# Four graph layers on eight cores: GpSimd splits the second half of w1 before the residual step, and TensorE gets six more warm-up products

## The chip, the cores and the metric

One Trainium2 chip runs the program on 8 of its cores. Each core computes 2 of the 16 graphs and no core talks to another. A time is the device time in microseconds (us) of the slowest core. Each core has TensorE (PE, the matrix products; PEld is its weight load), VectorE (DVE), ScalarE (ACT), GpSimd (POOL), SyncE (SP, which only issues DMAs here), the on-chip memory SBUF and the accumulator memory PSUM.

## The reference

x is (16, 512, 256), adj is (16, 512, 512) with entries 0 and 1, and four layers run one after the other on the same adj:

```python
x = L0(x, adj)   # layer norm, 8-head attention with bias 0.1*adj where adj > 0, wo, residual, layer norm, MLP 256-1024-256 (w1, gelu, w2)
x = L1(x, adj)   # 8-head masked attention, wo, residual, layer norm
x = L2(x, adj)   # 1-head masked attention over 256 channels, wo, residual, layer norm
x = L3(x)        # for each label d in 1..4: mean of x over the neighbours with adj == d; linear, relu;
                 # GRU-like gates (ri, rh, zi, zh, ni, nh), blend with x, layer norm
```

In layer 0, the residual is `x1 = residual + (out @ wo + bo)` and the MLP is `x1 + gelu(n2 @ w1 + b1) @ w2 + b2`.

## The kernel before

Everything is one program with five instruction queues. The order of the steps on each queue is written out by hand in the table ORDERS: a step is `kind.index@stage`, and stages 0 and 1 are layer 0 of the core's graph 0 and graph 1, stages 2 and 3 are layer 1 of the two graphs (layer 2 of graph 0 also carries @2), and the steps that begin with `end_` are layer 2 of graph 1 and layer 3 of both graphs (there @0 and @1 are the graphs). Engines wait for one another only by semaphores; each engine runs its own list strictly in order.

Float32 products are made of three products of high and low parts (`product`, L317 to L319): a weight w is split into `hi = round(w)` and `lo = w - hi`. The first weights are split by ACT and DVE. w1 and w2 of layer 0 are split by GpSimd in the steps mlpw.0 to mlpw.3, each half a matrix: a CAST (L837) and a subtraction, TENSOR_TENSOR (L839), on 128 x 1024 elements. mlpw.0 and mlpw.1 are the halves of w1; both wait for the same DMA of w1. The MLP's first products, the steps `up`, wait for both (`mlp_split` at 4).

GpSimd's step res.0@0 (L814) adds bo to the residual x of graph 0, in place, also 128 x 1024. It waits for the DMA of the bias rows (`rows_loaded`) and for the first layer norm. The DVE step x1.0@0 (L1531) waits for it.

In layer 0 the attention of a graph ends so: DVE multiplies by the reciprocal sums (`scale`, L1521), ACT makes the high part (`mixhi`, L1292), DVE the low part (`mixlo`, L1525), which reads two tensors in SBUF, and TensorE multiplies by wo:

```python
elif k == "mixlo":
    mix_hi.wait(dve, g, i + 1)
    dve.scalar_tensor_tensor(out=mixT[:, 1, i], in0=raw[:, i], scalar=..., in1=mixT[:, 0, i].bitcast(F32), ...)
elif k == "project":
    mix_hi.wait(pe, g, GROUPS)
    mix_lo.wait(pe, g, GROUPS)
```

The row step of a score tile on DVE (`row`, L1502) reads the scores in PSUM and the bias in SBUF and writes to SBUF.

Late in the program TensorE goes from layer 1 to the rest: it computes the first map products of graph 0 (map.0@2 to map.3@2), turns graph 1's x (end_turnx.0@1 and end_turnx.1@1, L1103, eight 128 x 128 transposes, which wait for the DVE step that finishes that x, L1554), and then the first label products (end_label.0@0, L1195 to L1199, which wait for the low parts of the maps, L1667). "Warm-up products" are products of the identity with itself whose result nobody reads (steps `warm`, L918); WARM lists how many each step issues.

Of the kernel before, what the change touches and what calls it, by code (L numbers as in the profile page):

```python
# [28 lines left out]
GRAPHS = 2  # L29
P = 128  # L30
# [16 lines left out]
TILES = HEADS * NT  # L47
# [1 line left out]
STACKED = 16 * 4  # L49
SCORES = 3  # L50
PROBS = 4
WARM = (14, 0, 3, 5, 8, 5, 8)
RING = 2
QUADS = 3
EARLY = 3
# [15 lines left out]
def steps_of(orders, engine):  # L71

    for step in orders[engine].split():
# [41 lines left out]
            score2.3@2 turn2.1@2 score.26@3 turn.22@3 mix.3@3 mix2.0@2 turn.23@3 score.27@3 score.28@3 score.29@3  # L115
            turn2.2@2 turn.24@3 turn.25@3 score.30@3 mix2.1@2 turn.26@3 score.31@3 turn2.3@2 mix2.2@2 turn.27@3
            mix.4@3 turn.28@3 turn.29@3 mix2.3@2 turn.30@3 turn.31@3 spread.0@3 mix.5@3 mix.6@3 mix.7@3 spread.1@3
            turnout.0@2 warm.6@2 turnout.1@2 project.0@3 project.1@3 map.0@2 map.1@2 map.2@2 map.3@2 end_turnx.0@1
            end_turnx.1@1 end_label.0@0 end_label.1@0 end_query.0@1 end_label.2@0 end_query.1@1 end_value.0@1
            end_label.3@0 end_score.0@1 end_value.1@1 end_score.1@1 end_score.2@1 end_label.4@0 end_label.5@0  # L120
            end_label.6@0 end_label.7@0 end_turn.0@1 end_score.3@1 end_map.4@0 end_turn.1@1 end_mix.0@1 end_map.5@0
            end_turn.2@1 end_mix.1@1 end_map.6@0 end_turn.3@1 end_mix.2@1 end_map.7@0 end_mix.3@1 end_label.8@0
# [96 lines left out]
            end_centre.1@1 end_norm3.1@1  # L219
        """,  # L220
        "pool": """
            ident.0@0 rstd1.0@0 rstd1.1@0 rstd1.0@1 rstd1.1@1 mlpw.0@0 res.0@0 mlpw.1@0 rstd2.0@0 addb2.0@0
            nextsplit.0@2 mlpw.2@0 hi.0@0 hi.1@0 hi.2@0 hi.3@0 nextsplit.1@2 mlpw.3@0 nextsplit.2@2 res.0@1 hi.4@0
            hi.5@0 hi.6@0 hi.7@0 rstd2.0@1 addb2.0@1 hi.0@1 hi.1@1 hi.2@1 hi.3@1 hi.4@1 hi.5@1 hi.6@1 hi.7@1
            thirdsplit.0@2 thirdsplit.1@2 res.0@2 thirdsplit.2@2 thirdsplit.3@2 nextsplit.3@2 rstd2.0@2
# [145 lines left out]
def program(nc, shared, a, out, w, w_next, w_third, w3, orders):  # L371

    name = "all"
    with ExitStack() as ctx:
# [13 lines left out]
        ident, power, xres, no_edge, bias = shared.ident, shared.power, shared.xres, shared.no_edge, shared.bias  # L388
# [60 lines left out]
        score_bank = ctx.enter_context(nc.psum_tensor(f"{name}_score_bank", [P, SCORES, N], F32))  # L449
        turn_bank = ctx.enter_context(nc.psum_tensor(f"{name}_turn_bank", [P, 2, N], F32))  # L450
        mix_bank = ctx.enter_context(nc.psum_tensor(f"{name}_mix_bank", [P, 1, N], F32))
# [19 lines left out]
        scores, biased, probs, turned = ph.sem("scores"), ph.sem("biased"), ph.sem("probs"), ph.sem("turned")  # L471
# [48 lines left out]
        end_query = [[shared.halves[1 + 2 * c][h].rearrange("p c m -> p (c m)") for c in range(CT)] for h in range(2)]  # L520
        end_value = [shared.value0, end_value1[:]]
# [176 lines left out]
        with nc.Block(no_gpsimd_drain=True) as block:  # L698
# [203 lines left out]
            def _(pe):  # L902
# [5 lines left out]
                for k, i, g in steps_of(orders, "pe"):  # L908
                    s, n = g % GRAPHS, TILES * g + i
                    if k == "warm":  # L910


                        if i == 0:
                            pe.wait_ge(made, 3)
                        elif g:
                            pe.wait_ge(mix_raw, GROUPS * 2 * GRAPHS)
                        for _ in range(WARM[i]):
                            pe.matmul(mix_bank[:, 0, 0:P], ident[:], ident[:], start=True, stop=True)  # L918
                    elif k == "score":
                        b, q, h = place(i, g)  # L920
                        if q == 0:
# [1 line left out]
                        if n >= SCORES:  # L923
                            pe.wait_ge(biased, n + 1 - SCORES)
                        pe.matmul(score_bank[:, n % SCORES], stack[b][:, 0, h, q * P:(q + 1) * P], stack[b][:, 1, h],  # L925
                                  start=True, stop=True).then_inc(scores, 1)
# [8 lines left out]
                    elif k == "mix":  # L935
# [8 lines left out]
                        for t in range(NT):  # L944
                            for h in range(GH):
# [3 lines left out]
                                               start=t == 0, stop=t == NT - 1)  # L949
# [228 lines left out]
                    elif k == "end_label":  # L1178
# [13 lines left out]
                        for b in range(NT):  # L1192
                            near = end_mask[g][:, d % 2, b, m * P:(m + 1) * P]
                            if b:
                                pe.matmul(end_bank[g][:, m, 0:D], near, end_mapped_lo[g][:, b, d % 2], start=False, stop=False)  # L1195
                            mm = pe.matmul(end_bank[g][:, m, 0:D + 2], near, end_mapped_hi[g][:, b, d % 2],  # L1196
                                           start=b == 0, stop=b == NT - 1)
# [12 lines left out]
                    elif k == "end_gate":  # L1210
                        i, n = divmod(i, 4)
# [648 lines left out]
```

## Time and profile before

| what | value |
|---|---|
| median of 3 runs | 397.25 us (396.56 to 398.67) |
| profiled execution: span of the slowest core | 395.3 us |
| spans of the eight cores | 390.6 to 395.3 us |
| PE busy, slowest core | 374.7 us (95%) |
| DVE / ACT / POOL busy | 303.4 us (77%) / 251.1 us (64%) / 92.4 us (23%) |
| chain that ended last, by engine | PE 80%, DVE 6%, issue 4%, SPq 3%, DMA 3%, ACT 2%, POOL 1% |

The profiled execution is one execution of its own. Its whole time is not among the three runs; the part of it that the trace shows is its span, 395.3 us, which lies 1.95 us below the median. Busy time is a sum over the whole span: it doesn't say which wait ends last at a given place. PEclk is the granted clock of TensorE as a share of full speed (2.4 GHz): 1.00 is that level, 0.50 is 1.2 GHz, and a value between them is a stretch with some of each. A time in a row counts from the core's own first instruction.

### The profile page before, as it was taken

Reading aid. Unit: us, or ns where it says so; the run is one execution under the profiler, and the core shown is the slowest. Engines: PE = TensorE matmul, PEld = TensorE weight load, DVE = VectorE, ACT = ScalarE, POOL = GpSimd, SP = SyncE. Lnnn points to the kernel's source line nnn. Section 1 sums busy time; section 2 is a strip of 40 time slices with the busy share of each in tenths; the row PEclk is TensorE's granted clock in tenths of the full one; section 3 lists DMA queues with packets and bytes.
Section 4 is the critical chain, followed back from the end, with each engine's and each line's share of the span. In section 5 each row is a group of like instructions: output and inputs, shape, how many; then the busy total and the mean of one; then the engine's idle time right before and its main releaser. Section 6 shows DMA issues by size and latency. Waiting matters only on the chain.

```text
span 395.3 us, 9187 instructions; the slowest of 8 cores (390.6 to 395.3 us)
## 1 busy us (share of the span) xinstructions
PE 374.7 (95%) x3300; PEld 327.8 (83%) x3300; DVE 303.4 (77%) x714; ACT 251.1 (64%) x516; POOL 92.4 (23%) x103
## 2 busy tenths in 40 slices
PE   8889999799999999999999999999899999999991
PEld 7769788787988888989879888997799888889990
DVE  4979999897667696667878968988786886355785
ACT  3889999697778588985789778954233143121330
POOL 2100113267810032029200430011660100101231
PEclk9999999899999999999999999999999999999996
DMA  7779877910000783023276720113100000000011
GB/s 205 207 166 218 196 157 206 227 26 2 2 2 0 157 198 73 2 34 156 57 160 172 175 108 0 34 52 144 71 0 2 1 2 2 0 0 2 2 54 53
DMA packets 16044, 32.86 MB, mean 83 GB/s; under 512 B 2816, under 2 KB 2816, under 8 KB 15488
## 3 DMA queue, kind: packets, MB, share of 16 engines
q1 hardware_dynamic: 16000, 32.28, 32.2%
q8 instruction: 27, 0.44, 0.5%
q14 instruction: 17, 0.14, 0.1%
HBM read 14.44 MB, written 1.05 MB: 39 GB/s over the span
## 4 chain that ended last, share of the span: by engine, by line
PE 80%; DVE 6%; issue 4%; SPq 3%; DMA 3%; ACT 2%; POOL 1%; DVEq 0%; ACTq 0%
PE all_turn_bank L932 13%; PE all_dense L317 9%; PE all_dense L319 8%; PE all_dense L318 8%; PE all_score_bank L925 7%; PE all_mix_bank L946 7%; PE all_bank L317 5%; PE all_bank L318 5%; PE all_bank L319 5%; PE all_bank L1196 4%; SPq L748 3%; PE all_bank L1195 3%; DMA all_stack<-shared_parts 2%; PE all_dense L905 1%; PE all_bank L1199 1%
## 5 line engine op out<-in xcount | busy, mean ns | idle before, releaser
L1256 ACT ACTIVATE all_prob<-all_prob,all_low 128x512 f32<-128x512 f32 x128 | 91.5, 718 | 10.5 <-DVE all_low L1502 9.8
L932 PE MATMUL all_turn_bank<-shared_ident,all_prob 128*128 128x128 f32 x512 | 73.7, 275 | 0.6 <-ACT all_probT L1262 0.4
L932 PEld LDWEIGHTS all_turn_bank<-shared_ident,all_prob 128*128 128x128 f32 x512 | 59.8, 141 | 11.5 <-issue 3.6
L925 PE MATMUL all_score_bank<-all_stack 128*128 128x512 f32 x128 | 51.2, 447 | 1.9 <-DMA all_stack<-shared_parts 1.9
L1502 DVE CUSTOM_DVE_ANT_0 all_prob<-all_score_bank,shared_bias_arrived 128x512 f32<-128x512 f32 x64 | 42.5, 684 | 7.6 <-PE all_turn_bank L932 4.8
L1262 ACT ACTIVATE all_probT<-all_turn_bank 128x512 f32<-128x512 f32 x73 | 41.9, 590 | 8.3 <-PE all_turn_bank L932 8.1
L1502 DVE CUSTOM_DVE_ANT_0 all_prob<-all_score_bank,shared_no_edge 128x512 f32<-128x512 f32 x64 | 42.6, 683 | 2.4 <-PE all_score_bank L925 2.0
L1510 DVE COPY all_probT<-all_turn_bank 128x512 f32<-128x512 f32 x55 | 37.2, 683 | 3.0 <-PE all_turn_bank L932 2.9
L946 PE MATMUL all_mix_bank<-all_probT,all_value 128*32 128x128 f32 x1024 | 33.2, 275 | 0.0
L946 PEld LDWEIGHTS all_mix_bank<-all_probT,all_value 128*32 128x32 f32 x1024 | 26.4, 110 | 5.5 <-issue 5.1
L925 PEld LDWEIGHTS all_score_bank<-all_stack 128*128 128x128 f32 x128 | 21.9, 191 | 5.9 <-DMA all_stack<-shared_parts 2.6
L1256 ACT ACTIVATION_READ_ACCUMULATOR all_prob<-all_prob,all_low 128x1 f32 x128 | 24.6, 192 | 0.0
L788 POOL TENSOR_SCALAR all_veps<-all_mean_var 128x2 f32<-128x2 f32 (+1 forms) x8 | 1.5, 193 | 88.5 <-DVE all_mean_var L1476 88.3
L317 PE MATMUL all_dense<-shared_w2h,all_hidden 128*128 128x256 f32 x64 | 18.5, 288 | 0.0
L1572 DVE TENSOR_TENSOR all_hidden<-shared_gelu,all_hidden 128x512 fp32r<-128x512 f32 x16 | 11.9, 756 | 8.2 <-POOL all_hidden L866 8.1
L318 PE MATMUL all_dense<-shared_w2h,all_hidden 128*128 128x256 f32 x64 | 18.0, 281 | 0.0
L319 PE MATMUL all_dense<-shared_w2l,all_hidden 128*128 128x256 f32 x64 | 18.0, 281 | 0.0
L866 POOL CAST all_hidden<-shared_gelu 128x512 fp32r<-128x512 f32 x16 | 9.9, 624 | 27.5 <-ACT shared_gelu L1327 18.5
L1196 PE MATMUL all_bank<-shared_feats,all_stack 128*128 128x258 f32 x64 | 15.3, 286 | 0.5 <-DVE shared_bias L1667 0.4
L1327 ACT ACTIVATE shared_gelu<-all_dense,shared_columns 128x512 f32<-128x512 f32 x16 | 10.7, 688 | 7.4 <-PE all_dense L319 7.4
L1196 PE MATMUL all_bank<-all_mapped_hi,all_end_probT 128*128 128x258 f32 x64 | 15.2, 284 | 0.0
L317 PE MATMUL all_dense<-shared_feats,all_wqkh 128*128 128x512 f32 x32 | 13.4, 418 | 1.5 <-DVE shared_feats L1568 1.2
(376 smaller groups left out, 1067.5 us busy)
## 6 DMA issues: line engine op xcount, KB each, us to landing
all_stack<-shared_parts SPq DMA_DIRECT2D x64, 128.0 KB, 2.4
all_stack<-shared_adj SPq DMA_DIRECT2D x48, 128.0 KB, 3.5
all_stack<-all_hidden SPq DMA_DIRECT2D x16, 128.0 KB, 4.6
shared_xres<-x SPq DMA_DIRECT2D x4, 256.0 KB, 5.3
shared_adj_arrived<-adj SPq DMA_DIRECT2D x2, 512.0 KB, 8.3
shared_gelu<-adj SPq DMA_DIRECT2D x2, 512.0 KB, 8.2
shared_w1l_arrived<-L_gnn_w SPq DMA_DIRECT2D x1, 1024.0 KB, 7.3
shared_w2l_arrived<-L_gnn_w SPq DMA_DIRECT2D x1, 1024.0 KB, 9.6
```

Source lines behind the costliest of these rows:

```text
L317: pe.matmul(out, lh, rh, start=first, stop=False)
L318: pe.matmul(out, ll, rh, start=False, stop=False)
L319: return pe.matmul(out, lh, rl, start=False, stop=last)
L925: pe.matmul(score_bank[:, n % SCORES], stack[b][:, 0, h, q * P:(q + 1) * P], stack[b][:, 1, h], start=True, stop=True).then_inc(scores, 1)
L932: mm = pe.transpose(turn_bank[:, n % 2, b * P:(b + 1) * P], prob[:, n % PROBS, b * P:(b + 1) * P], ident[:])
L946: mm = pe.matmul(mix_bank[HD * h:HD * (h + 1), 0, q * P:(q + 1) * P], value[s][:, t, HD * (GH * b + h):HD * (GH * b + h + 1)], probT[:, qu ...
L1196: mm = pe.matmul(end_bank[g][:, m, 0:D + 2], near, end_mapped_hi[g][:, b, d % 2], start=b == 0, stop=b == NT - 1)
L1256: act.activation(prob[:, n % PROBS], prob[:, n % PROBS], ACT.Exp, bias=low[s][:, column(i, g):column(i, g) + 1], scale=-1.0, accum_out=tot ...
L1262: act.activation(probT[:, slot(i, g)[0], slot(i, g)[1]], turn_bank[:, n % 2], ACT.Copy)\
L1502: dve.tensor_tensor_reduce(prob[:, n % PROBS], score_bank[:, n % SCORES], (bias if g < GRAPHS else no_edge)[s][:, q], -HEAD_SCALE, 3e38, A ...
L1510: dve.tensor_copy(probT[:, slot(i, g)[0], slot(i, g)[1]], turn_bank[:, n % 2]).then_inc(copied[n % 2], 1)
L1572: dve.tensor_tensor(hidden[:, 1, i % 4], gelu[:, i % 4], hidden[:, 0, i % 4].bitcast(F32), ALU.subtract).then_inc(hid_lo.of(g), 1)
```

## The change

Two edits. In GpSimd's list, mlpw.1 moves ahead of res.0@0. In TensorE's list, warm.7@2 (5 products) goes in behind map.3@2, and warm.8@2 (1 product) between end_turnx.1@1 and the first label product. The new warm-up products wait until all row steps have read the scores (`biased`) and write to score_bank instead of mix_bank.

```diff
-WARM = (14, 0, 3, 5, 8, 5, 8)
+WARM = (14, 0, 3, 5, 8, 5, 8, 5, 1)
...
-            turnout.0@2 warm.6@2 turnout.1@2 project.0@3 project.1@3 map.0@2 map.1@2 map.2@2 map.3@2 end_turnx.0@1
-            end_turnx.1@1 end_label.0@0 end_label.1@0 end_query.0@1 end_label.2@0 end_query.1@1 end_value.0@1
+            turnout.0@2 warm.6@2 turnout.1@2 project.0@3 project.1@3 map.0@2 map.1@2 map.2@2 map.3@2 warm.7@2
+            end_turnx.0@1 end_turnx.1@1 warm.8@2 end_label.0@0 end_label.1@0 end_query.0@1 end_label.2@0 end_query.1@1 end_value.0@1
...
-            ident.0@0 rstd1.0@0 rstd1.1@0 rstd1.0@1 rstd1.1@1 mlpw.0@0 res.0@0 mlpw.1@0 rstd2.0@0 addb2.0@0
+            ident.0@0 rstd1.0@0 rstd1.1@0 rstd1.0@1 rstd1.1@1 mlpw.0@0 mlpw.1@0 res.0@0 rstd2.0@0 addb2.0@0
...
                         if i == 0:
                             pe.wait_ge(made, 3)
-                        elif g:
+                        elif i == 6:
                             pe.wait_ge(mix_raw, GROUPS * 2 * GRAPHS)
+                        elif i > 6:
+                            pe.wait_ge(biased, TILES * 2 * GRAPHS)
                         for _ in range(WARM[i]):
-                            pe.matmul(mix_bank[:, 0, 0:P], ident[:], ident[:], start=True, stop=True)
+                            pe.matmul(score_bank[:, 0, 0:P] if i > 6 else mix_bank[:, 0, 0:P], ident[:], ident[:], start=True, stop=True)
```

GpSimd's list around the two halves of w1 (shared_w1h and shared_w1l), before:

```order
L837 CAST shared_w1h<-shared_w1l_arrived 128x1024
L839 TENSOR_TENSOR shared_w1l<-shared_w1l_arrived,shared_w1h 128x1024
L814 TENSOR_TENSOR shared_xres<-shared_xres,all_rows 128x1024
L837 CAST shared_w1h<-shared_w1l_arrived 128x1024
L839 TENSOR_TENSOR shared_w1l<-shared_w1l_arrived,shared_w1h 128x1024
```

And after:

```order
L837 CAST shared_w1h<-shared_w1l_arrived 128x1024
L839 TENSOR_TENSOR shared_w1l<-shared_w1l_arrived,shared_w1h 128x1024
L837 CAST shared_w1h<-shared_w1l_arrived 128x1024
L839 TENSOR_TENSOR shared_w1l<-shared_w1l_arrived,shared_w1h 128x1024
L814 TENSOR_TENSOR shared_xres<-shared_xres,all_rows 128x1024
```

The residual step has gone behind the second half of w1; nothing else on GpSimd moves.

TensorE's list at the end of the maps (all_dense from shared_parts) and the start of the label products, before:

```order
L317 MATMUL all_dense<-shared_parts,shared_w2h 128x512
L318 MATMUL all_dense<-shared_parts,shared_w2h 128x512
L319 MATMUL all_dense<-shared_parts,shared_w2h 128x512
L1103 MATMUL all_bank<-shared_ident,shared_xres 128x128 x8
L1196 MATMUL all_bank<-shared_feats,all_stack 128x258
```

And after:

```order
L317 MATMUL all_dense<-shared_parts,shared_w2h 128x512
L318 MATMUL all_dense<-shared_parts,shared_w2h 128x512
L319 MATMUL all_dense<-shared_parts,shared_w2h 128x512
L920 MATMUL all_score_bank<-shared_ident 128x128 x5
L1105 MATMUL all_bank<-shared_ident,shared_xres 128x128 x8
L920 MATMUL all_score_bank<-shared_ident 128x128
L1198 MATMUL all_bank<-shared_feats,all_stack 128x258
```

Five products stand ahead of the eight transposes and one behind them. The new code lines move every later line of the kernel by two.

## Rows read from the trace of the kernel before

**Rows 1.** Spans and granted clock of all cores.
```profile
core 0: 395.3 us, clock 0.986
core 1: 391.2 us, clock 0.994
core 2: 393.5 us, clock 0.994
core 3: 391.5 us, clock 0.993
core 4: 394.9 us, clock 0.986
core 5: 390.6 us, clock 0.992
core 6: 392.9 us, clock 0.992
core 7: 393.3 us, clock 0.986
```

**Rows 2.** Timeline, DVE, L1525, cores 0, 1, 2, 4, 6 (start us, us).
```profile
69.80 3.38 DVE L1525 SCALAR_TENSOR_TENSOR all_hidden<-all_raw,shared_columns,all_hidden 128x512 fp32r<-128x512 f32 x2
70.07 1.41 DVE L1525 SCALAR_TENSOR_TENSOR all_hidden<-all_raw,shared_columns,all_hidden 128x512 fp32r<-128x512 f32 x2
70.85 2.64 DVE L1525 SCALAR_TENSOR_TENSOR all_hidden<-all_raw,shared_columns,all_hidden 128x512 fp32r<-128x512 f32 x2
70.81 2.38 DVE L1525 SCALAR_TENSOR_TENSOR all_hidden<-all_raw,shared_columns,all_hidden 128x512 fp32r<-128x512 f32 x2
69.26 3.43 DVE L1525 SCALAR_TENSOR_TENSOR all_hidden<-all_raw,shared_columns,all_hidden 128x512 fp32r<-128x512 f32 x2
```

**Rows 3.** Timeline, POOL, core 0, 48 to 72 us.
```profile
48.69 2.39 POOL L839 TENSOR_TENSOR shared_w1l<-shared_w1l_arrived,shared_w1h 128x1024 fp32r<-128x1024 f32 x1
66.12 2.41 POOL L814 TENSOR_TENSOR shared_xres<-shared_xres,all_rows 128x1024 f32<-128x1024 f32 x1 [15.05 <-DMA all_rows<-rows]
68.46 1.06 POOL L837 CAST shared_w1h<-shared_w1l_arrived 128x1024 fp32r<-128x1024 f32 x1
69.60 2.37 POOL L839 TENSOR_TENSOR shared_w1l<-shared_w1l_arrived,shared_w1h 128x1024 fp32r<-128x1024 f32 x1
```

**Rows 4.** Timeline, POOL, core 1, second half of w1.
```profile
67.23 2.38 POOL L839 TENSOR_TENSOR shared_w1l<-shared_w1l_arrived,shared_w1h 128x1024 fp32r<-128x1024 f32 x1
```

**Rows 5.** Chain that ended last, core 0 (start us, us, what).
```profile
71.52 1.77 issue
```

**Rows 6.** Windows, core 0: PE, PEld, DVE, ACT, POOL busy; PEclk, DMA, GB/s.
```profile
75.00:80.00 5.00, 5.00 (x32) 4.62 (x32) 3.61 (x12) 3.39 (x9) 0.00 (x0) 0.76 1.01 218
```

**Rows 7.** Timeline, PE, first turn of graph 1, cores 0, 1, 2, 4, 6, 7.
```profile
278.42 1.09 PE L1103 MATMUL all_bank<-shared_ident,shared_xres 128*128 128x128 f32 x8 [1.24 <-DVE shared_xres L1554]
274.37 1.09 PE L1103 MATMUL all_bank<-shared_ident,shared_xres 128*128 128x128 f32 x8 [1.24 <-DVE shared_xres L1554]
276.84 1.09 PE L1103 MATMUL all_bank<-shared_ident,shared_xres 128*128 128x128 f32 x8 [1.21 <-DVE shared_xres L1554]
276.17 1.09 PE L1103 MATMUL all_bank<-shared_ident,shared_xres 128*128 128x128 f32 x8 [1.21 <-DVE shared_xres L1554]
276.01 1.09 PE L1103 MATMUL all_bank<-shared_ident,shared_xres 128*128 128x128 f32 x8 [1.23 <-DVE shared_xres L1554]
274.59 1.09 PE L1103 MATMUL all_bank<-shared_ident,shared_xres 128*128 128x128 f32 x8 [1.24 <-DVE shared_xres L1554]
```

**Rows 8.** Windows, core 4, 278 to 280 us.
```profile
278.00:280.00 2.00, 2.00 (x11) 2.00 (x10) 2.00 (x3) 0.01 (x1) 2.00 (x2) 0.50 0.00 0
```

**Rows 9.** Timeline, PE, core 0: older products (L918), first label product (L1196).
```profile
265.02 1.95 PE L918 MATMUL all_mix_bank<-shared_ident 128*128 128x128 f32 x16
279.92 0.36 PE L1196 MATMUL all_bank<-shared_feats,all_stack 128*128 128x258 f32 x1 [0.41 <-DVE shared_bias L1667]
```

**Rows 10.** Timeline, DVE, core 0, one row step at 49 us.
```profile
49.21 0.69 DVE L1502 CUSTOM_DVE_ANT_0 all_prob<-all_score_bank,shared_bias_arrived 128x512 f32<-128x512 f32 x1
```

## The prediction

> **What bounds the kernel now.** I read the view of the cores first, since the time is that of the slowest. The spans fall into groups [rows 1]: cores 1, 3 and 5 end at 390.6 to 391.5 us, cores 0 and 4 at 395.3 and 394.9, cores 2, 6 and 7 at 392.9 to 393.5. All compute the same amount, so something costs some cores 2 to 4 us and spares others. Cores 4, 7 and 0 also have the lowest mean clock, 0.986 against 0.992 to 0.994. Then I read the chain of waits of the slowest core, which is TensorE nearly throughout (80% of the span): wherever TensorE stands still, the end moves. One long stop in it has no releaser in the view: 1.77 us at 71.52 [rows 5]. In the code, TensorE stands there before project.0@0, which waits for the low parts mixlo.
>
> The timelines of DVE and GpSimd beside that stop explain it. The two mixlo instructions took 1.41 us together on core 1, but 3.38 on core 0, 2.64 on core 2, 2.38 on core 4 and 3.43 on core 6 [rows 2]. On core 0 GpSimd's subtraction for the second half of w1 ran from 69.60 to 71.97 [rows 3], and the mixlo pair was started at 69.80 and done at 73.18. That is 71.97 and somewhat less than 1.41 behind it, so the first instruction got its data when GpSimd was through. On core 1 the same subtraction ended at 69.61 [rows 4], before mixlo began at 70.07, and nothing was stretched. That subtraction and the CAST before it (1.06 us) had been ready since w1 arrived; they stood behind the residual step, which waited 15.05 us for its bias rows [rows 3].
>
> Behind the stop, core 0 runs at a mean clock of 0.76 from 75 to 80 us [rows 6], so TensorE was at its lower level (1.2 GHz) for about half of those 5 us, which cost about 1.2 us.
>
> The second place is the passage from the maps to the label products. TensorE is idle for 1.21 to 1.24 us before the turn of graph 1 on all six cores shown [rows 7] and for 0.41 us before the first label product [rows 9]. From that turn to the end core 0 takes 395.3 - 278.42 = 116.9 us, core 1 116.8, core 2 116.7, core 6 116.9, but core 4 takes 118.7 and core 7 118.7 [rows 1, 7]. Core 4's clock stands at 0.50 just then, from 278 to 280 us [rows 8]. So on two of eight cores the clock fell to 1.2 GHz there, and it cost 1.9 us each.
>
> **Part 1, the order on GpSimd.** mlpw.1 adds no instruction. It now starts when mlpw.0 ends, at 48.69 + 2.39 = 51.08 on core 0, and takes 1.06 + 2.39 plus two issue gaps, until about 54.6. The residual step finds GpSimd free, starts when its rows land (66.12) and ends at 68.53 as before, 1.27 us ahead of mixlo. So x1, which needs it, is no later, and `up` gets its weights earlier. From 68.53 on GpSimd has no work until the second layer norm.
>
> The gain per core I take from distances instead of adding pieces. From the start of mixlo to the turn of graph 1 the cores need [rows 2, 7]:
> - core 1 (not stretched): 274.37 - 70.07 = 204.30
> - core 0: 278.42 - 69.80 = 208.62, which is 4.3 more, of which stretch 3.38 - 1.41 = 1.97
> - core 2: 276.84 - 70.85 = 205.99, 1.7 more, stretch 1.23
> - core 4: 276.17 - 70.81 = 205.36, 1.1 more, stretch 0.97
> - core 6: 276.01 - 69.26 = 206.75, 2.4 more, stretch 2.02
>
> A stretch arrives whole 200 us later, and with it a little more (0.1 to 0.5 us; on core 0 the clock's 1.2 and about 1.1 that I can't place). I expect each core at 204.3.
>
> What mlpw.1 does in its new place, 51.1 to 54.6, the trace doesn't show. From below it costs nothing: the first half's subtraction ran from 48.69 to 51.08, and the row step beside it at 49.21 took 0.69 us [rows 3, 10]; DVE has only row steps, copies out of PSUM and parts made from PSUM in the new window. From above it holds DVE for its whole 3.45 us. I take nothing, since the row is of the same pair of instructions, and keep the other end as a rival. A gain below nothing is excluded: no one waits for w1 then.
>
> **Part 2, six products.** Sixteen such products took 1.95 us [rows 9], 0.12 each, so five take 0.6 us. They start behind map.3 and lie in the idle 1.24 us before the turn; the sixth takes 0.12 of the idle 0.41. Their own wait, for all row steps of layer 1, is long over, since TensorE has turned those tiles before. Behind them in the queue stand the turn and the label products, which wait for DVE (L1554, L1667) anyway. Cost: 0; without that cover 0.7. Their worth is what the fall of the clock cost, 1.9 us on a core that has one. Idle time goes from 1.24 + 0.41 to about 0.6 + 0.3. The nearest row to that smaller gap is the clock on cores 0, 1, 2 and 6, which stayed up even with the full gap. So I take the fall as gone, with 0 as the other end.
>
> The Trainium skill ("TensorE: Matmul & The Clock Gate", section "Why this matters for your kernels") wants idle stretches avoided that are longer than either gap here; by it the products would change nothing, and the sum would lose its second term. The trace disagrees: core 4's clock was at 0.50 within 2 us of a gap of 1.21 us [rows 7, 8]. That outcome is the first rival below.
>
> **The sum.** Expected ends: core 0 395.3 - 4.3 = 391.0; core 1 391.2; core 2 393.5 - 1.7 = 391.8; core 3 391.5; core 4 394.9 - 1.1 - 1.9 = 391.9; core 5 390.6; core 6 392.9 - 2.4 = 390.5; core 7 393.3 - 1.9 = 391.4. The slowest is then 391.9, which is 3.4 below 395.3. Neither edit does it alone: without the first core 0 stays at 395.3, without the second core 4 stays at 393.8. The profiled span lies 1.95 us below the median of the runs; with the same distance the time is 391.9 + 1.95 = 393.9, and I say 394.0.
>
> **Rivals.**
> - *The products don't hold the clock.* For it: two falls on eight cores look like chance, and two idle pieces are left. Against: a third of the idle time is filled or more. One late core falls: 391.9 + 1.9 = 393.8, so 395.7.
> - *The residual step takes the place of the subtraction.* It is the same kind of instruction, 2.41 us, and ends only 1.27 us before mixlo on core 0 [rows 2, 3]. If the bias rows land more than that later, it stretches mixlo and also delays x1. Two us later: 0.7 of stretch, 2 at most, plus the clock's 1.2 on a bad core: 392.6 to 395, so 394.6 to 397, middle 395.8. The Trainium skill ("SBUF — State Buffer", section "Who interferes with whom") says that a DVE instruction with two SBUF inputs and a GpSimd instruction that reads SBUF take the shared port pair one after the other. By that the residual step would hold mixlo just as the subtraction did; the stretched rows agree with it.
> - *The stretch is not GpSimd's doing* (DMA traffic, say, which is heavy there: 218 GB/s [rows 6]). Then the first edit changes nothing and core 0 stays: 397.2. Against it: the stretch ends with the subtraction, and core 1 has none.
> - *Slower: mlpw.1 holds DVE in its new place.* If row steps do wait there, 3.45 us are lost on every core in a stretch where TensorE is fed by DVE, and a gap of that size brings the lower clock as at 71.52, 1.2 us more [rows 5, 6]. 391.9 + 3.45 + 1.2 = 396.6, so 398.5. It is slower as soon as the loss is over the 3.4 gained. The row at 49.21 speaks against it.
>
> **How the numbers follow.** Forecast 0.65; products without effect 0.15; residual step in the way 0.10; stretch of another cause 0.05; slower 0.05. Half a per cent, 2.0 us, is about what a measurement of this kernel tells from no change: 395.3 and 399.2 are the bounds. The forecast is all faster but for chance landings (0.63 of 0.65); of the products' rival a third (0.05), since the fallen core need not be a late one; of the residual step's 0.05. That gives faster 0.73, within 0.22; slower, from the last case and noise, 0.05. The range: the forecast's cores end within 391.3 to 392.6, which with 1.95 and the scatter of the runs shown gives 392.4 to 395.2; the first two rivals have their middles at 395.7 and 395.8 and reach it to 396.4, and some 2 in 10 are left outside.
>
> **What would show it.** Right: both w1 halves on GpSimd before 56 us; the two mixlo instructions at 1.4 us on every core; no stop of TensorE before project.0@0 and clock 1.00 from 70 to 80 us on all cores; 204.3 us from mixlo to the turn; five products in the gap, the turn still released by DVE; 116.8 us from the turn to the end on all cores. Wrong: row steps above 0.7 us between 51 and 55; a mixlo pair over 1.5 us beside the residual step; a clock of 0.5 behind the first label products in spite of the six.

## The result, and the profile after

The changed kernel takes 394.36 us (median of 15 runs, 393.62 to 397.14). The kernel before, run beside it, takes 396.56 us (median of 15). The ratio is 0.9959, 95% interval 0.9940 to 0.9977: 0.4% faster. The prediction's 394.0 us is 0.4 us off. But the forecast was made against a median of 397.25, and the kernel before turned out at 396.56 in 15 runs, so the gain is 1.6 to 2.2 us where 3.3 was forecast. By the ratio it lies just inside the 0.5% that the prediction called no change, to which it gave 0.22; by the bound of 395.3 us that stands there it counts as faster. (One run of before at 427 us was disturbed, with cores at a lower clock, and is left out of the ratio; such runs are left out of the numbers below.)

The view of the cores of the changed kernel stands against [rows 1]:

```profile
core 0: 391.2 us, clock 0.993
core 1: 391.0 us, clock 0.990
core 2: 391.7 us, clock 0.994
core 3: 391.7 us, clock 0.992
core 4: 391.1 us, clock 0.991
core 5: 390.1 us, clock 0.994
core 6: 390.3 us, clock 0.993
core 7: 391.4 us, clock 0.992
```

The groups are gone. All eight cores end within 1.6 us, where 4.7 us lay between them before, and the slowest is at 391.7 (forecast: 391.9). No mean clock is at 0.986 any more.

GpSimd's timeline on core 0, against [rows 3]:

```profile
49.83 1.04 POOL L837 CAST shared_w1h<-shared_w1l_arrived 128x1024 fp32r<-128x1024 f32 x1
50.95 2.40 POOL L839 TENSOR_TENSOR shared_w1l<-shared_w1l_arrived,shared_w1h 128x1024 fp32r<-128x1024 f32 x1
66.10 2.40 POOL L814 TENSOR_TENSOR shared_xres<-shared_xres,all_rows 128x1024 f32<-128x1024 f32 x1 [12.75 <-DMA all_rows<-rows]
```

And DVE's timeline on core 0: two instructions beside the second half of w1, and the mixlo pair, against [rows 10] and [rows 2]:

```profile
51.31 0.68 DVE L1504 CUSTOM_DVE_ANT_0 all_prob<-all_score_bank,shared_bias_arrived 128x512 f32<-128x512 f32 x1
51.92 0.75 DVE L1603 SCALAR_TENSOR_TENSOR shared_adj<-all_dense,shared_columns,shared_adj 128x512 fp32r<-128x512 f32 x1
...
69.33 1.41 DVE L1527 SCALAR_TENSOR_TENSOR all_hidden<-all_raw,shared_columns,all_hidden 128x512 fp32r<-128x512 f32 x2
```

The second half of w1 is split by 53.35 and holds up nothing: the row step and the parts step beside it take their usual 0.68 and 0.75 us, although each reads one tensor in SBUF (the other is in PSUM). The mixlo pair takes 1.41 us, on all eight cores, and TensorE no longer stops ahead of project.0@0 on any of them.

TensorE's granted clock on core 0 around the old stop (windows with busy times by engine, then the clock, third from the end), against 0.76 in [rows 6]:

```profile
70.00:75.00 5.00, 4.82 (x40) 4.73 (x41) 5.00 (x16) 5.00 (x14) 0.00 (x0) 1.00 1.05 209
75.00:80.00 5.00, 5.00 (x62) 4.04 (x61) 4.97 (x16) 4.05 (x10) 1.60 (x3) 1.00 0.91 207
```

The passage to the label products: the last map product of the kernel before on core 0, then TensorE's timeline of core 3 in the changed kernel, against [rows 7, 9]:

```profile
276.80 0.39 PE L319 MATMUL all_dense<-shared_parts,shared_w2h 128*128 128x512 f32 x1
...
273.25 0.39 PE L319 MATMUL all_dense<-shared_parts,shared_w2h 128*128 128x512 f32 x1
273.48 1.27 PE L920 MATMUL all_score_bank<-shared_ident 128*128 128x128 f32 x10
274.86 1.09 PE L1105 MATMUL all_bank<-shared_ident,shared_xres 128*128 128x128 f32 x8
275.78 0.39 PE L920 MATMUL all_score_bank<-shared_ident 128*128 128x128 f32 x2
276.36 0.36 PE L1198 MATMUL all_bank<-shared_feats,all_stack 128*128 128x258 f32 x1 [0.19 <-issue]
```

The idle 1.24 us before the turn have disappeared: five products are 10 records, 1.27 us. The turn starts 1.61 us behind the last map product (274.86 - 273.25), where it was 1.62 (278.42 - 276.80), and 1.50 us ahead of the first label product, as before (279.92 - 278.42). So the products cost nothing. They end where DVE would have released the turn, and no wait for DVE is left in front of it. One view of one execution, then, agrees with the prediction nearly to the tenth. The runs don't, and the experiments had to tell why.

### The profile page after: what moved, and what is told of

Same layout as the page of the kernel before. It is cut to its first block, busy times and chain, and to the rows that moved or that the text cites. A ratio compares the mean times of both kernels' runs of the same rounds, so it can differ in the third digit from the quotient of the medians.

```text
span 391.4 us, 9211 instructions; the slowest of 8 cores (390.1 to 391.7 us)
## 1 busy us (share of the span) xinstructions
PE 373.8 (96%) x3312; PEld 327.7 (84%) x3312; DVE 300.8 (77%) x714; ACT 250.8 (64%) x516; POOL 92.2 (24%) x103
## 4 chain that ended last, share of the span: by engine, by line
PE 85%; DVE 4%; DMA 3%; issue 3%; ACT 2%; SPq 1%; POOL 0%; DVEq 0%; ACTq 0%
PE all_turn_bank L934 15%; PE all_dense L317 9%; PE all_dense L319 9%; PE all_dense L318 9%; PE all_score_bank L927 8%; PE all_mix_bank L948 8%; PE all_bank L317 5%; PE all_bank L318 5%; PE all_bank L319 5%; PE all_bank L1198 4%; PE all_bank L1197 3%; DMA shared_adj_arrived<-adj 2%; PE all_dense L905 1%; DMA all_stack<-shared_parts 1%; PE all_bank L1201 1%
```

## The experiments

Beside ratios, two numbers are used that come from the spans and clocks which every run lists for its eight cores: the mean over the runs of the slowest core's span, and the share of all cores with a mean clock under 0.989. They tell more of a scatter over cores than one profiled execution. By the scatter of the runs, such a mean span is good to about 0.2 us for the kernel before and 0.1 to 0.5 us for the others (standard errors, my estimate).

**Each edit alone.** Both halves and the whole on one chip. The order alone is the kernel before with

```diff
-mlpw.0@0 res.0@0 mlpw.1@0 rstd2.0@0
+mlpw.0@0 mlpw.1@0 res.0@0 rstd2.0@0
```

> Only the first edit: mlpw.1 ahead of res.0 on GpSimd; TensorE as before. Theory (two separate causes): the two mixlo instructions take 1.4 us on all eight cores, no stop of TensorE before project.0 of graph 0, but the clock may still fall behind the turn of graph 1 (two of eight cores before, 1.9 us each), so the time lies between before and the changed kernel: 394.5 to 396, by the sum of the prediction 395.7. Rival (the products do all the work): as before, 396.6. Rival (the order does all): as the changed kernel, 394.4, and no fall of the clock beside the maps.

The products alone are the changed kernel with that line turned back.

> Only the second edit: six warm-up products; GpSimd as before. Theory: some cores keep a mixlo pair of 2.3 to 3.4 us, where the bias rows land at about 66 us, and the clock stays at 1.00 from the maps to the label products on all cores. Time 395.5 to 396.6, since the slowest core is mostly one with a stretched pair. Rival (products do all): 394.4.

> The changed kernel again beside its two halves on the same chip. Theory: 394.4 and a ratio of 0.994 to 0.998 to the kernel before; faster than either half alone by 0.5 to 1.5 us. If one half alone is as fast, the other edit does nothing. Spans of single cores over 393.5 us in some runs show what scatter is left.

| kernel | median us | ratio to before (95%) | slowest core, mean | cores under 0.989 |
|---|---|---|---|---|
| before (33 runs) | 396.2 | | 394.05 | 0.24 |
| order alone | 396.2 | 0.9991 (0.9958 to 1.0023) | 394.15 | 0.23 |
| products alone | 395.3 | 0.9984 (0.9957 to 1.0011) | 393.77 | 0.14 |
| both | 394.7 | 0.9961 (0.9934 to 0.9987) | 393.08 | 0.08 |

The times alone decide little: the order alone, at 396.2, is just above the expected 394.5 to 396, the products alone, at 395.3, just below 395.5 to 396.6, and the interval of either half holds the ratio of the whole. In the times of its slowest core the order alone isn't to be told from the kernel before. The traces tell more. In the order alone the pair is at 1.41 us on all eight cores, so that cause is gone; but two cores fall to the lower clock behind the turn. This is the pair on core 0, then the windows of core 7:

```profile
72.01 1.41 DVE L1525 SCALAR_TENSOR_TENSOR all_hidden<-all_raw,shared_columns,all_hidden 128x512 fp32r<-128x512 f32 x2
```

```profile
276.00:278.00 2.00, 2.00 (x12) 2.00 (x12) 2.00 (x3) 0.12 (x1) 2.00 (x2) 0.56 0.00 0
278.00:280.00 2.00, 2.00 (x10) 1.82 (x10) 0.99 (x1) 0.00 (x0) 1.92 (x2) 0.59 0.00 0
```

and these of core 0, which was the slowest with 394.9 us, since it fell twice:

```profile
24.00:28.00 4.00, 3.45 (x16) 2.71 (x15) 3.54 (x9) 3.48 (x8) 0.00 (x0) 0.67 0.90 199
278.00:280.00 2.00, 2.00 (x11) 2.00 (x10) 2.00 (x3) 0.07 (x1) 2.00 (x2) 0.50 0.00 0
```

In the profile of the products alone no core falls behind the turn, but three have a stretched pair (2.71, 2.38 and 2.67 us on cores 0, 3 and 6). GpSimd's subtraction and the pair on core 0:

```profile
69.36 2.37 POOL L839 TENSOR_TENSOR shared_w1l<-shared_w1l_arrived,shared_w1h 128x1024 fp32r<-128x1024 f32 x1
```

```profile
70.24 2.71 DVE L1527 SCALAR_TENSOR_TENSOR all_hidden<-all_raw,shared_columns,all_hidden 128x512 fp32r<-128x512 f32 x2
```

So each edit removes its own trouble and leaves the other. That the largest of eight spans is set by whichever is left, and each edit shows its worth only when the other is there, fits the table but isn't shown by it: the whole is 0.7 us below the products alone in the mean of the slowest core, and the standard error of that difference is 0.5.

**What stretches the mixlo pair.** The changed kernel with one more GpSimd step behind the residual step, on the buffer `norm`, which nobody uses then:

```diff
+elif k == "hog":
+    turned_x.wait(pool, 1, CT)
+    mix_scaled.wait(pool, 0, GROUPS)
+    pool.tensor_tensor(norm[:], norm[:], norm[:], ALU.add)
```

> The changed kernel with one more GpSimd instruction: an addition of 128 x 1024 elements on a buffer that is free then (two SBUF inputs, 2.4 us), behind the residual step and started when the attention of graph 0 is scaled, just ahead of mixlo. Theory (a GpSimd instruction that reads SBUF holds back a DVE instruction with two SBUF inputs until it ends): the mixlo pair takes about 3.4 us on all eight cores, TensorE stops about 1.8 us before project.0, and the slowest core is 2.5 to 4 us later, 397 to 398.5. Rival (the stretch comes of DMA traffic): the pair stays at 1.4 us and the time at 394.4.

GpSimd's and then DVE's timeline, core 0:

```profile
68.51 1.89 POOL L819 TENSOR_TENSOR all_norm<-all_norm 128x1024 f32<-128x1024 f32 x1 [4.12 <-DVE all_raw L1527]
```

```profile
68.89 2.72 DVE L1531 SCALAR_TENSOR_TENSOR all_hidden<-all_raw,shared_columns,all_hidden 128x512 fp32r<-128x512 f32 x2
```

The pair takes 2.72 or 2.73 us on all eight cores. The addition ends at 70.40 and the pair at 71.61, 1.21 us behind it, which is what core 0 of before shows too (71.97 and 73.18 [rows 2, 3]). It was shorter than I had written (1.89 us, not 2.4), hence a stretch of 1.31 and not 2, and a time below the 397 to 398.5 expected. The median is 396.7 us against 394.7 for the changed kernel on the same chip; the mean span over all cores goes from 391.46 to 392.73, by 1.27 us (standard error 0.2): the stretch arrives whole at the end.

It arrives without a fall of the clock. TensorE's stop and its clock behind it (third from the end), core 0:

```profile
71.72 0.35 PE L317 MATMUL all_dense<-all_woh,all_hidden 128*128 128x256 f32 x1 [1.11 <-issue]
```

```profile
75.00:80.00 5.00, 5.00 (x61) 4.04 (x61) 4.97 (x18) 4.25 (x10) 1.21 (x2) 1.00 0.33 86
```

The clock stays at 1.00 there on all eight cores, and on all eight of the kernel with the two CASTs below. Counted over all profiles, 23 cores had a stretched pair and one of them fell behind it: core 0 of before, whose stop was 1.77 us. Core 6 of before stopped 1.81 us and didn't fall.

The same with three memsets of 128 x 1024 elements in the place of the addition, one after the other (about 1 us each), which write `norm` and read nothing:

> The changed kernel with three GpSimd memsets of 128 x 1024 elements, which only write SBUF, at the place where the added addition stood. Theory (only a GpSimd instruction that reads SBUF holds the DVE instruction back): the mixlo pair stays at 1.4 us on all cores. Rival (any GpSimd instruction on SBUF does): 2 us or more.

GpSimd's timeline and DVE's, core 0:

```profile
68.60 2.98 POOL L823 MEMSET all_norm<- 128x1024 f32 x3 [3.31 <-DVE all_raw L1531]
```

```profile
69.00 1.41 DVE L1535 SCALAR_TENSOR_TENSOR all_hidden<-all_raw,shared_columns,all_hidden 128x512 fp32r<-128x512 f32 x2
```

Nothing is stretched, on any core. And with two CASTs from `norm` to `norm` (one SBUF input each; the profile calls them COPY):

> The changed kernel with two GpSimd CASTs of 128 x 1024 elements (one SBUF input each, 1.04 us) where the added addition stood, just ahead of mixlo. Theory (any GpSimd instruction that reads SBUF holds the pair back until it ends): the mixlo pair takes 2 us or more on all cores, since the first CAST starts about 0.4 us before it and lasts 1.04. Rival (only one with two SBUF inputs does): 1.4 us.

GpSimd's timeline and DVE's, core 0:

```profile
69.28 2.49 POOL L823 COPY all_norm<-all_norm 128x1024 f32<-128x1024 f32 x2 [4.24 <-DVE all_raw L1531]
```

```profile
69.67 2.64 DVE L1535 SCALAR_TENSOR_TENSOR all_hidden<-all_raw,shared_columns,all_hidden 128x512 fp32r<-128x512 f32 x2
```

2.64 or 2.65 us on all eight cores. The hold goes both ways here: one CAST takes 1.04 us and the other 1.39, and the pair ends 0.54 us behind the second (71.77 and 72.31). So it is reading SBUF on GpSimd's side that counts, not the number of its inputs. The DMA traffic was there with the memsets too (no stretch), so it isn't the cause. Together with the row steps, which aren't touched by the split beside them, this is what the Trainium skill ("SBUF — State Buffer", section "Who interferes with whom") states of a DVE instruction with two SBUF inputs.

**What lets the clock fall behind the turn.** A pair of kernels in which the turn of graph 1 also waits for the last low part of the maps. One leaves that time idle, without any of the six products:

```diff
 summed.wait(pe, last1, 4)
+pe.wait_ge(map_lo, NT)
...
-... map.3@2 warm.7@2
-end_turnx.0@1 end_turnx.1@1 warm.8@2 end_label.0@0
+... map.3@2
+end_turnx.0@1 end_turnx.1@1 end_label.0@0
```

> The changed kernel without the six products, and the turn of graph 1 also waits for the last low part of the maps, so TensorE's idle piece before the turn grows from 1.2 to about 2.5 us or more. Theory (idle TensorE there lets the clock fall): more than a quarter of the cores, up to all, have a clock of 0.5 behind the turn and a mean clock under 0.989; the slowest core is 1 to 3 us over that of the kernel before's second half: 395.5 to 398. Rival (the falls have nothing to do with the idle piece): one or two of eight cores as in the kernel before.

the other has the wait and nine products in the place of five (WARM = (..., 9, 1)):

> The same added wait, but nine products (18 passes, 2.2 us) before the turn and one behind. Theory: no core falls there, the share of cores with a mean clock under 0.989 is about 0.1 as in the changed kernel, and the time is 394.5 to 396 with the cost of the wait in it, at least 1 us below the idle form. Rival: same falls and same time as the idle form.

TensorE's timeline of the idle form, core 5, then its windows:

```profile
276.59 1.08 PE L1106 MATMUL all_bank<-shared_ident,shared_xres 128*128 128x128 f32 x8 [2.47 <-issue]
```

```profile
276.00:280.00 4.00, 3.41 (x20) 3.44 (x21) 2.54 (x4) 1.09 (x2) 2.18 (x1) 0.69 0.00 0
280.00:284.00 4.00, 4.00 (x24) 3.60 (x23) 1.97 (x2) 0.60 (x1) 3.83 (x6) 0.89 0.02 4
```

and of the filled form, core 0:

```profile
273.70 2.17 PE L920 MATMUL all_score_bank<-shared_ident 128*128 128x128 f32 x18
276.35 1.06 PE L1106 MATMUL all_bank<-shared_ident,shared_xres 128*128 128x128 f32 x8 [0.47 <-issue]
```

```profile
276.00:280.00 4.00, 3.65 (x29) 3.59 (x30) 2.54 (x4) 1.09 (x2) 2.44 (x2) 1.00 0.21 77
```

With 2.47 us idle, cores 0, 1, 2 and 5 fell, four of eight; with products in it none did, though the turn came just as late behind the maps. The medians are 397.15 and 396.37 us, the mean of the slowest core 395.10 and 394.50. The difference of 0.6 us is under the 1 us expected, and the interval of either ratio (0.9982 to 1.0036 and 0.9966 to 1.0025) holds the other, so the traces carry this verdict and not the times. The filled form is also slower than I expected (394.5 to 396): its ratio is 0.9995 where the changed kernel has 0.996, so moving the turn back costs more than the products save. Its share of cores under 0.989 is 0.34 and not the expected 0.1; 0.43 in the idle form and 0.41 in the kernel before on that chip say why that number tells little there (more below).

Only the last of the six products, with 0 in the place of 5:

> The changed kernel with only the last of the six products; the idle piece before the turn is whole again (1.2 us). Theory (the five carry the effect): falls behind the turn on some of eight cores, and the time lies near that of the order alone, 395.5 to 396.2. Rival (one product behind the turn is enough): no fall there, 394.6.

TensorE's timeline, core 0:

```profile
273.56 1.06 PE L1105 MATMUL all_bank<-shared_ident,shared_xres 128*128 128x128 f32 x8 [1.27 <-issue]
```

395.5 us, ratio 0.9976 (0.9947 to 1.0005), share of cores under 0.989 0.18. In its profile no core fell behind the turn, against my expectation; with two of eight elsewhere that happens one time in ten, so the trace decides nothing, and the time lies between the order alone and the whole. Whether the single product does something by itself stays open; the count over the runs below speaks against it.

Counted over all profiles, 8 cores each: with the six products or more (the changed kernel twice, the products alone, the three with added GpSimd work, the filled gap, and the three with products at the start, below), no core of 80 fell behind the turn. Without the five, 8 of 32 did: 2 before, 2 in the order alone, 4 in the idle form, 0 with one product.

The runs divide in a similar way in another number, the distance of a run's time from the span of its slowest core. It is over 2.25 us in 48 of 113 runs without the five products (5 of 12 with one product) and in none of 89 with them. What makes up that distance isn't known.

**What scatter is left.** Single cores of the changed kernel still end late in some of its runs: one at 394.3, 394.6 and 395.4 us in three of the first 15. The traces show one place where falls gather, 8 to 32 us, where the clock fell under 0.75 in a 4 us window on 8 of the 88 cores profiled without products there (single cores also fell at 44 to 52 and at 68 to 76 us). For instance core 6 of the kernel with the added addition:

```profile
24.00:28.00 4.00, 3.90 (x17) 3.56 (x18) 3.58 (x10) 3.45 (x10) 0.00 (x0) 0.57 0.91 202
```

So I put four products where TensorE waits ahead of the first value product:

```diff
-WARM = (14, 0, 3, 5, 8, 5, 8, 5, 1)
+WARM = (14, 4, 3, 5, 8, 5, 8, 5, 1)
...
-warm.3@0 qk.0@0 qk.1@0 v.0@0
+warm.3@0 qk.0@0 qk.1@0 warm.1@0 v.0@0
```

> The changed kernel with four more products between the second query/key product of graph 0 and its first value product, where TensorE is idle 0.3 to 1.8 us at 14 to 16 us. In the traces so far 4 of 48 cores fell to the lower clock between 8 and 32 us. Theory: the scatter left in the changed kernel comes of those falls; with the products they are rarer, the share of cores under 0.989 goes from 0.1 to 0.05 or less, and the median goes from 394.6 to 394.0. Rival (start of the scores is set by the stack DMAs, and falls there come of another idle piece): no change, 394.6.

> The changed kernel with four more products between the second query/key product and the first value product, a second time, on whichever chip comes. Theory: ratio to the kernel before 0.992 to 0.996, median 394.0 to 394.4, no deep fall of the clock between 12 and 32 us. Rival (chance in the first look): as the changed kernel, 0.996 and 394.6.

The first gave 394.1 us, 0.9937 (0.9916 to 0.9958), the second, on another chip, 393.1 us, 0.9921 (0.9896 to 0.9946). Both lie below the changed kernel's 0.996; the changed kernel itself wasn't run beside them. TensorE's timeline, core 5 of the second:

```profile
14.01 1.05 PE L920 MATMUL all_mix_bank<-shared_ident 128*128 128x128 f32 x8
16.34 0.36 PE L317 MATMUL all_dense<-all_wvh,shared_feats 128*128 128x256 f32 x1 [1.27 <-DVE shared_parts L1603]
```

The products lie in idle time. None of the 16 profiled cores falls below 0.83 in a 4 us window between 12 and 32 us, and the second's 11 runs have no core under 0.989. The mean of the slowest core is 391.33 us there. In the first the share was 0.45, not the 0.05 or less that I expected, on the chip where the kernel before had 0.41. So the theory that rarer falls make the gain is not shown: 8 of 88 cores without these products and 0 of 24 with them (the kernel below included) is a difference that chance alone gives one time in ten. The second's median is 0.9 us below the range expected, and that is more than rarer falls explain: one core in ten had a clock under 0.989 in the changed kernel, and a fall costs some 2 us, yet the mean span over all cores is 390.3 against 391.4 (on different chips; the kernel before has 392.0 and 391.9 beside them). In the profiles the gain is there before mixlo, whose start is at 69.5 and 69.2 us in the mean of eight cores against 69.8 and 69.9 in the changed kernel. Where it comes from is open.

The same with four more products ahead of the first score:

```diff
+... qk.2@0 qk.3@0 warm.9@0 score.0@0
```

> The same plus four more products (8 passes, 1.05 us) ahead of the first score of graph 0, where TensorE waits for DMAs. Theory: the falls at 24 to 28 us are also rarer and the largest core span drops by another 0.3 us; if the scores are not waiting for the DMAs on a core, it loses up to 1 us there instead: 393.6 to 394.8.

394.8 us, 0.9964 (0.9938 to 0.9989), mean of the slowest core 393.20: 1.7 us more than with the first four alone, where the expectation allowed for up to 1 us. These products aren't free. Which wait they lengthen wasn't followed up.

## Why the prediction was right or wrong

**The time** of 394.0 was met (394.36), within the range. **The gain** was not: 1.6 us by the ratio where 3.3 was forecast. That the time came out so close is in part luck. The 1.95 us added at the end is the distance of one execution's span from the median of three others; the runs of the changed kernel happen to have 1.89 in the mean, those of the kernel before 2.1 to 2.3.

- *The mixlo pair is held by GpSimd's subtraction.* Right, and shown: a read of SBUF on GpSimd stretches it on all eight cores, a memset doesn't, and with mlpw.1 moved and no read added it is 1.41 us on every profiled core.
- *A stretch arrives whole at the end.* Right: 1.31 us of stretch on every core made the mean span 1.27 us longer. But the 1.2 us that the clock added on core 0 came on one of 23 cores with a stretch.
- *mlpw.1 costs nothing in its new place.* Right; the rival of a held DVE is out, by the rows at 51 and 52 us.
- *Residual step in the way.* It still reads SBUF just ahead of mixlo, and the experiments show that such a step would hold it. In no profile did the rows land so late: the smallest distance on 96 cores is 0.83 us, on core 0 of the changed kernel (66.10 + 2.40 = 68.50, mixlo at 69.33). The danger is near, but the case didn't come.
- *Six products take 0.7 us.* Half of what they take. The row of the older products [rows 9] has 16 records, but its step issues 8 products: each is two passes. Five take 1.27 us and just fill the gap of 1.24. It cost nothing, but with a gap of 0.7 us, which I would have called covered, it would have cost 0.6.
- *The products keep the clock up.* Right: 0 of 80 cores against 8 of 32. The Trainium skill ("TensorE: Matmul & The Clock Gate", section "Why this matters for your kernels") asks to avoid idle stretches longer than these, and by that rule the products would have changed nothing. The traces disagree, with falls after gaps of 1.2 us on two of eight cores in each of two kernels.
- *The sum.* This is the step that missed. It began at 395.3 - 4.3 for core 0, as if a core like that were the slowest in every execution. Core 0 had the longest kind of stretch, a fall of the clock behind it that one core in 23 has, and 1.1 us that I couldn't place. Over 33 runs the slowest core of the kernel before has a mean span of 394.05, so the starting point was 1.2 us too high. And at the other end I took 391.9, a value without any other trouble, where the changed kernel's runs have 392.9 and 393.1, because clock falls in other places, which the profile of before happened not to have, strike some core in a part of the runs. 394.05 - 393.0 is 1.0 (standard error 0.4), and that, not 3.4, is what the spans gave. The times gave a little more, 1.4 us in the mean on that chip (396.38 to 395.02), because the distance of a run's time from its slowest span also shrank, from 2.3 to 1.9 us, where the sum had 1.95 at both ends.

Each trouble strikes only some of eight cores in an execution, and I had treated it as certain; the prediction even says that two falls on eight cores look like chance, and draws from that only a chance for the rival.

## What to carry to other kernels

When the time is that of the slowest of several cores, one profiled execution shows which troubles there are, but not what they cost: take the mean of the slowest core from the spans of many runs before subtracting anything. Two troubles that strike single cores can hide each other in the largest of eight spans, so test the fixes together before throwing one away. And on GpSimd, look at what runs beside each DVE instruction with two SBUF inputs on the path: a read there holds it, a memset doesn't.

## What was not expected of the hardware

- A fall to 1.2 GHz can follow an idle piece of only 1.2 us (two of eight cores in two kernels, none of eight in a third), and with 2.47 us idle half of the cores fell. The same kernel with the same gap falls on one core and not on the next.
- On the chip of the gap kernels, cores 0 to 3, which are one die, dipped slightly, two or all four of them at a time, in each of the four kernels profiled there (0.81 to 0.98 in 4 us windows at about 20, 136 and 290 us); the profiles of the other chips show nothing of the kind. It moves the share of cores under 0.989, which was 0.41 for the kernel before there against 0.24 and 0.26 on the two other chips, so shares from that chip are compared with no others.
- A stop of TensorE of 0.8 to 1.8 us at about 72 us was followed by a fall of the clock on one of 23 cores, and the idle 1.2 us before the turn on 4 of 24.
- A GpSimd addition of a buffer to itself took 1.89 us, the subtraction of two different ones of the same size 2.39.
